# Query projections of three batches: ahead of the first cross-attention scores, or inside the first four steps

**Profiler page.** How to read it: one execution, slowest core, us unless ns; L and a number is a source line. 1 busy time by engine, 2 the same in 40 slices (tenths; PEclk the granted TensorE clock), 3 DMA queues, 4 the chain that set the end, 5 groups by cost and what they waited for, 6 DMA issues and landing times.

```text
span 570.4 us, 8806 instructions; the slowest of 8 cores (565.7 to 570.4 us)
## 1 busy us (share of the span) xinstructions
PE 514.2 (90%) x3209; PEld 350.9 (62%) x3209; DVE 336.5 (59%) x605; ACT 290.4 (51%) x470; POOL 147.2 (26%) x176
## 2 busy tenths in 40 slices
PE   4979888798898866999999999999999998999992
PEld 4857666577666645555556555555556443898881
DVE  3743364443476672897777878878787500533346
ACT  4302555435344120458776677767777697422222
POOL 1411958866565427111001001010000000000003
PEclk9989999799998996999999999999999999999997
DMA  8771564574762616946448182662611140222201
GB/s 233 180 222 35 155 181 124 153 144 110 120 205 85 106 56 127 94 116 120 90 85 133 57 128 60 119 116 67 121 57 56 39 123 0 78 72 56 55 2 60
DMA packets 35080, 59.02 MB, mean 103 GB/s; under 512 B 9929, under 2 KB 20874, under 8 KB 35034
## 3 DMA queue, kind: packets, MB, share of 16 engines
q1 hardware_dynamic: 29418, 48.18, 39.2%
q10 hardware_dynamic: 5616, 10.23, 6.6%
HBM read 49.10 MB, written 9.19 MB: 102 GB/s over the span
## 4 chain that ended last, share of the span: by engine, by line
PE 51%; DVE 4%; DMA 3%; issue 1%; ACT 1%; POOL 0%; ACTq 0%; DVEq 0%; POOLq 0%
PE c_ps_st L1731 12%; PE c_ps_pv L1745 11%; PE c_ps_mx L120 10%; DMA low_scratch<-c_size_col 3%; PE f_ps_u L1201 2%; PE f_ps_y L1221 2%; PE f_ps_u L1202 2%; PE f_ps_y L1224 2%; PE f_ps_g L1202 2%; PE f_ps_g L1201 2%; PE c_ps_mx L125 2%; PE c_ps_mx L72 1%; PE c_ps_mx L74 1%; DVE c_pmax L1861 1%; PE c_ps_mx L73 1%
## 5 line engine op out<-in xcount | busy, mean ns | idle before, releaser
L1830 ACT ACTIVATE c_prob<-c_ps_st 120x800 f32<-120x800 f32 (+1 forms) x192 | 156.6, 838 | 80.5 <-PE c_ps_st L1731 77.0
L1861 DVE TENSOR_REDUCE c_pmax<-c_ps_mx 128x1 f32<-128x480 f32 (+1 forms) x252 | 150.7, 651 | 33.2 <-PE c_ps_mx L120 32.7
L1745 PE MATMUL c_ps_pv<-c_prob,vaug 120*17 120x400 f32 (+1 forms) x768 | 83.2, 505 | 2.3 <-issue 2.3
L981 POOL TENSOR_TENSOR e_cx_l<-e_cx_f,e_cx_h 128x480 fp32r<-128x480 f32 (+1 forms) x48 | 61.2, 1284 | 26.8 <-ACT e_cx_h L752 25.8
L1731 PE MATMUL c_ps_st<-c_qst,kst 128*120 128x400 f32 (+1 forms) x144 | 40.8, 374 | 0.2
L1731 PE MATMUL c_ps_st<-qst,kst 128*120 128x400 f32 (+1 forms) x144 | 40.5, 362 | 0.0
L1731 PEld LDWEIGHTS c_ps_st<-c_qst,kst 128*120 128x120 f32 (+1 forms) x144 | 22.4, 182 | 26.5 <-issue 12.6
L1989 POOL CAST gate_h<-c_stage 128x512 fp32r<-128x512 int32 x12 | 7.3, 612 | 117.8 <-DMA c_stage<-gate 117.8
L120 PE MATMUL c_ps_mx<-kst,c_qst 96*128 96x480 f32 (+3 forms) x108 | 37.5, 399 | 0.1
L1731 PEld LDWEIGHTS c_ps_st<-qst,kst 128*120 128x120 f32 (+1 forms) x144 | 24.2, 182 | 18.0 <-issue 15.3
L752 ACT CAST e_cx_h<-e_cx_f 128x480 fp32r<-128x480 f32 (+1 forms) x36 | 21.4, 599 | 26.0 <-PE e_ps_v L634 26.0
(11 more groups left out here) (223 smaller groups left out, 1073.0 us busy)
## 6 DMA issues: line engine op xcount, KB each, us to landing
e_cx_f<-ctxT SPq DMA_DIRECT2D x32, 240.0 KB, 4.2
kst<-kparts_scratch SPq DMA_DIRECT2D x36, 180.5 KB, 6.4
e_cx_f<-ctxT SPq DMA_DIRECT2D x16, 242.0 KB, 3.9
f_stage<-down SPq DMA_DIRECT2D x14, 256.0 KB, 2.9
c_stage<-gate ACTq DMA_DIRECT2D x13, 256.0 KB, 3.2
c_stage<-up ACTq DMA_DIRECT2D x13, 256.0 KB, 2.9
c_stage<-down ACTq DMA_DIRECT2D x13, 256.0 KB, 2.9
e_stage<-wqkv SPq DMA_DIRECT2D x6, 512.0 KB, 5.9
```

What stands on the lines that cost most here:

```text
L981: nc.gpsimd.tensor_tensor(cx_l[:, n % CX, 0:w], cx_f[:, n % CF, 0:w], cx_h[:, n % CX, 0:w].bitcast(F32), ALU.subtract).then_inc(cx_split, 1)
L1745: done = nc.tensor.matmul(ps_pv[32 * c:32 * c + VW, 0:REP * SEQ], vaug[0:KTN[k], b, k, GROUPS * part + c, :], prob[0:KTN[k], s % 2, c, :], ...
L1830: nc.scalar.activation(prob[0:KTN[k], s % 2, 2 * pair:2 * pair + 2, :], ps_st[0:KTN[k], pair, :, 0:REP * SEQ], ACT.Exp).then_inc(exp_done[ ...
L1861: nc.vector.reduce_max(out, scores, AX.X).then_inc(mx_read, 1)
```

**Old kernel.**

| what | value |
|---|---|
| time, median of 3 (range) | 573.8 us (572.98 to 574.66) |
| profiled execution: its time, its span | 572.19 us, 570.4 us |
| spans and granted clocks of the cores | 565.7 to 570.4 us, 0.972 to 0.979 |
| TensorE busy | 514.2 us (90%) |
| VectorE busy | 336.5 us (59%) |
| ScalarE busy | 290.4 us (51%) |
| granted clock, slice 213.9 to 228.1 us (one of 40) | 0.6 |
| granted clock, slices after it up to the last | 0.9 or more |
| TensorE busy in 240 to 250 us / 250 to 300 us | 10.00 / 50.00 us |
| send of a part of the projected queries (8 of them) | 150.0 KB each, 10.4 and 11.6 us to landing (medians of high and low parts) |
| load of a part of the query stacks | 100.0 KB, 2.9 us to landing |

**Computes.**

```python
x = _layernorm(x + attn(x)); x = _layernorm(x + xattn(x, ctx)); x = _layernorm(x + ffn(x))
# xattn
q = einsum('bqd,hd->bqh', rmsnorm(x, ln_w), wq)     # the query projections
k = einsum('bkd,hd->bkh', ctx, wk); v = einsum('bkd,hd->bkh', ctx, wv)
attn = softmax(einsum('bhqd,bhkd->bhqk', q, k) / sqrt(16))
out = einsum('bhqk,bhkd->bhqd', attn, v) @ wo
```

**Patch.** The four projections are taken from the list `first`, which keeps its eight "max" tiles, and each is put behind the first two "max" tiles (the second quarter) of one of the steps 0 to 3, between the scores of the first and of the second pair. The order of the ring, and so the banks, follow; sends and loads of the queries stay where they are in SyncE's program.

```diff
--- before.py
+++ after.py
@@ -1568,6 +1568,8 @@
                 parts[2] = [("out", h - 1)] + parts[2]
             if h % HALVES == 0 and h > 0 and k in AFTER:
                 parts[2] = [(AFTER[k], h // HALVES - 1)] + parts[2]
+            if s < CH:
+                parts[1] = parts[1] + [("features", s)]
             if s in (LOW_AT, FLAG_AT):
                 parts[2] = parts[2] + [("low" if s == LOW_AT else "flag", 0)]
             return parts
@@ -1577,9 +1579,7 @@
         NO_BANK = ("norm", "low", "flag")
         last = [("out", PARTS - 1)] + [(kind, BATCH - 1) for kind in AFTER.values()]
 
-        first = []
-        for m in range(CH):
-            first += [("features", m)] + [("max", MAXIMA + m * AHEAD // CH + n) for n in range(AHEAD // CH)]
+        first = [("max", MAXIMA + n) for n in range(AHEAD)]
 
         in_turn = first + [use for s in range(STEPS) for part in step_work(s) for use in part]
         place = {use: i for i, use in enumerate(use for use in in_turn + last if use[0] not in NO_BANK)}
```

**Estimate beforehand.** The prediction took TensorE to bound the kernel where the change acts, with hand-over pacing it ahead of the first scores; 3.2 us later use of the queries plus 1 us of clock gave +4.2 us, so 578.0 us, range 573.9 to 581.5.

**After the run.** Change in run time: +0.69%.

The kernel after the change takes 578.5 us (median; 574.97 to 581.39) beside 574.3 us of the kernel before on the same chip: ratio 1.0069, 95% interval [1.0043, 1.0095], so 4.0 us slower. Ratios and intervals go by fast executions alone (one of the kernel before took 624.16 us and is left out), so they differ a little from the quotient of the medians. The profiled execution took 580.55 us, its span 578.8 us on core 5.

The account below looks back on a forecast made before the run.

Parts of the forecast that it names:

- TensorE bounds the kernel there, so a stall is kept to the end: Where the change acts: TensorE's windows are 100% busy from 236 us, so a stall there stays until the end.
- The queries' way has no slack, and the move delays it by more than its queue clears: Batch 1's queries through DRAM to step 7: last split 7.6 us later, the queue that stretched 12.4 us clears.
- About 3 us saved on the way to step 7: Projections under the first steps: step 7 comes near 249 instead of 252, about 3 us saved on its own.
- The first scores came as forecast: Stage's start: without projections ahead, eight reductions of 0.59 us each bring the first scores to about 223.
- 4.0 to 4.6: Each of the four steps with a projection: a period of 4.0 to 4.6 us, against 2.9 without.
- Last split at 21.5 us after the first matmul: End of the fourth projection's split: at 239.6 on the trace's clock, 7.6 us later than before.
- 8 us for the last pair to land: Last pair of query sends to DRAM: 8 us estimated, with the queue that stretched 12.4 us clearing.
- the forecast 37.4: Use of batch 1's queries in step 7: at 255.5 on the trace's clock, 3.2 us later than 252.34.
- The way to a faster kernel that the prediction named: Unqueued last pair lands in 4 us, queries come at 251.5, no long idleness: 572.9 us; faster by over 0.3%: 0.12.
- TensorE idle for 6 us, the clock worth 1 us: At step 7: TensorE idles 6 us for the queries, and the lowered clock after it costs 1 us more.
- the sum, 4.2 us slower: Whole kernel: queries used 3.2 us later plus 1 us for the clock, +4.2 us; slower by over 0.3%: 0.66.

**Why the prediction was right, and which of its steps missed.**

Main cause. The queries of batches 1 to 3 go from TensorE through VectorE to DRAM and back before step 7 can use those of batch 1, and this way had little slack: before the change the last load landed just in time on two of eight cores (weight loads waited 0.26 and 0.40 us on it) and 1.2 to 3.8 us early on the other six. With the projections in steps 0 to 3 the last send leaves 24.7 us after the stage's first matmul instead of 14.4; its landing gets shorter, from a median of 10.2 to 3.9 us over the cores, and that is not enough. TensorE waits 0.70 to 3.12 us in step 7, and on five of eight cores its clock then runs low. With the same kernel, but loads of other queries that were already stored and no wait on the sends, the ratio to before was 0.9990 [0.9971, 1.0008] instead of 1.0069 [1.0043, 1.0095]: the wait and what it brings is the whole loss.

- "TensorE bounds the kernel there, so a stall is kept to the end": right. Cores 4 and 6 of the changed kernel used the queries 2.3 us later than the same cores before (36.7 and 34.3 us after the first matmul) and lost a further 2.3 us by the last weighing of values; nothing was won back.
- "The queries' way has no slack, and the move delays it by more than its queue clears": right. On the slowest core the last landing took 5.06 us instead of 12.4 us, so the queue cleared; the delay of the send, 10.3 us, was larger. But "no slack" was read from that core alone: six of eight had 1.2 to 3.8 us, and all of it was used up.
- "About 3 us saved on the way to step 7": wrong. The last scores ahead of step 7's use started 33.4 us after the first matmul in the median over the cores, before 33.9: 0.5 us saved. On core 5 of the changed kernel against core 0 of before idleness did fall, from 2.1 to 0.4 us (TensorE busy 31.68 of 33.77 us before, 33.10 of 33.49 after), but its busy time grew by 1.4 us. The first scores came as forecast, 4.98 us after the first matmul; the four steps with a projection then took 20.1 us, 5.0 us each, and not 4.0 to 4.6. Some 1.4 us of that is the clock, which stayed at 0.50 for 9 us and not for 5. A matmul of a projection starts every 0.25 us at the low level and every 0.14 us at the high one; one projection fell into the low stretch in both kernels, but now eight score tiles and the first scores lie ahead of it there. On core 1, where the clock was at 0.93 in the second 5 us, the four steps took 18.7 us and step 7 was reached 1.4 us sooner than on core 5. That is still 4.7 us for a step, so even there the forecast was too short. With the round trip taken out of both orders, the move gave 0.6 us at step 7 and nothing that can be told in the time (0.9990 against 1.0000).
- "Last split at 21.5 us after the first matmul" (as the prediction's 239.6 less 218.13): too early by nearly 3 us. Some 1.5 us of that were there at the first split, forecast at 8.9 and measured at 10.4 us on core 5, most of it because its projection ran at the low clock. The rest are the periods between the sends: 4.68, 4.70 and 4.45 us, 13.8 us in all and not 12.6. TensorE was busy for 13.4 of these 13.8 us; the estimate had counted only VectorE's reductions between two projections. "8 us for the last pair to land": too long, it was 3.1 to 5.1 us over the cores. These two errors cancel by luck, and only so is the use at 37.1 us after the first matmul on the slowest core close to the forecast 37.4. The way to a faster kernel that the prediction named, a last pair that lands in 4 us, did have its condition met (3.9 us in the median); it failed because the last send left 24.7 us after the first matmul and not 22.0.
- "TensorE idle for 6 us, the clock worth 1 us": the mechanism was right, both sizes were off. The idleness was at most 3.12 us, because step 7 was not reached early. The clock cost more than 1 us on the latest cores: 1.2 to 2.3 us by the traces, 2.3 against the same cores before and 1.2 against the kernel whose wait was filled with ten useless matmuls (231.2 and 232.4 us behind step 7), in which VectorE lagged afterwards. That filling took the ratio from 1.0069 to 1.0020 [1.0003, 1.0037] with no earlier use of the queries in the median over the cores. By the ratios the filling won some 2.8 us, and 1.1 us of loss remained; but the latest use came 1.1 us sooner in the filled kernel's trace, so 2.8 us may be too much for the clock. How the 4.0 us split between wait and clock is known no closer than that. The Trainium skill, page "TensorE: Matmul & The Clock Gate", Part 1, says that the throttled state is the default and activity releases it; the traces agree (0.50 behind 5.47 us and 3.12 us of idleness, 1.00 where the wait was filled).

The mechanism and the direction were read rightly from the trace of before. That the sum, 4.2 us slower, came so near the measured 4.0 us is in part luck, by the errors that cancel.

The dose fits as well. With the projections one step later the last send came 2.5 us later, the use 2.0 us later, and the ratio was 1.0096 [1.0064, 1.0127], which overlaps that of the changed kernel, so there it is the traces that show the dose; with one projection left ahead of the scores the last send came 2.3 us earlier, seven cores didn't wait, and the ratio was 1.0002 [0.9986, 1.0018]. So the time hangs on when the last send leaves and lands; that a projection inside a step costs more is excluded to within the interval of the run without the round trip.

**What to carry to other kernels.**

Before filler work is moved to a later place, follow its result to the next reader, here 10 to 12.5 us from the last send over landing and loads to the use; the slack of that reader, on every core, decides, not the idleness that the move fills. Price idleness of an engine with a clock of its own twice, as the wait and as the slow stretch behind it. And when a chain through memory grows by a few us, look at all cores: landings differ from core to core, and the slowest one makes the time.

**What the runs showed of the hardware that was not expected.**

The clock fell behind waits much shorter than the 5.61 us that the prediction went by. In the changed kernel's trace waits of 0.70 to 1.20 us left the next 8 us at 1.00; waits of 1.76 and 1.81 us had 0.79 behind them, and 2.71 to 3.12 us had 0.61 to 0.63. It doesn't go on falling with the wait: with the projections one step later, waits of 3.50 to 5.81 us had 0.63 to 0.79 behind them, and the longest had 0.79.

The stage's start shows the other side. Eight score matmuls, paced by VectorE, and the first step were followed by a clock of 0.60 to 0.66 in the second 5 us on 26 of the 32 cores of the four kernels that start so, and of 0.91 to 0.93 on the other six; what sets those six apart stays open. With twelve matmuls of a projection first it was 0.93 to 1.00 there on all 24 cores of three kernels.

At the end of the attention a flag goes through DRAM, and its landing varies. The write of 0.5 KB took 16.7 us on core 5 of the changed kernel, 6.7 to 15.1 us on the others and on the cores of before. The DMA issue that follows it, VectorE's reading and TensorE's wait:

```profile
485.60 0.24 SPq L1676 DMA_DIRECT2D c_size_row<-low_scratch  x1
488.36 0.28 DVE L1953 TENSOR_REDUCE c_size_most<-c_size_row 1x1 f32<-1x128 f32 x1 [19.45 <-DMA c_size_row<-low_scratch]
...
489.83 1.53 PE L1745 MATMUL c_ps_pv<-c_prob,vaug 120*17 120x400 f32 x8 [3.68 <-issue]
```

TensorE stood 3.68 us, the clock fell once more, and the rest of the kernel took 88.97 us instead of 86.0 to 86.5. The same wait is in other kernels' traces too (before: 2.33 and 1.91 us on two cores; two or three cores of eight in four of the five variants), so the traces tie it to no order of the projections. The Trainium skill, page "DMA: Bandwidth & Descriptors", section "Latency and other measured facts", puts an HBM access at 0.2 us on average and 2 us at high load, as the largest part of a transfer's fixed cost of about 2 us; these landings of 0.5 KB took far longer, and no run here shows why.

This wait makes up some 4 us of the 8.4 us between the two profiled executions, and no difference between medians was put down to it; whether it is a little more frequent after the change stays open.
